# The projection of a cross-attention and ternary FFN kernel: h in two scaled f16 parts, weights in bf16

### Which function is being tuned?

```python
def layernorm(x): return (x - mean(x)) / sqrt(var(x) + 1e-5)

def ternary_quant(w, g=64):              # along rows of w, groups of 64
    w = w.astype(bfloat16); w_g = w.reshape(-1, g)
    scale = clip(mean(abs(w_g), axis=-1), 1e-8, None)
    return (clip(round(w_g / scale), -1, 1) * scale).reshape(w.shape)

def attention(Q, K, V):                  # (16, 128, 512) each
    score = sigmoid(einsum('bdn,bdm->bnm', Q, K) / sqrt(128))
    return einsum('bvn,bnm->bvm', V, score)

def ffn(x):                              # w_gate_up (4096, 512), w_proj (512, 2048), f32
    gate, up = split(einsum('bsd,hd->bsh', x, ternary_quant(w_gate_up)), 2)
    h = silu(gate) * up
    hn = h * rsqrt(mean(h * h, axis=-1) + 2**-23)
    return einsum('bsh,dh->bsd', hn, ternary_quant(w_proj))

x = x + attention(layernorm(x), ctx, ctx)
x = x + ffn(layernorm(x))                # out, f32 (16, 128, 512)
```

### Which lines change?

h is stored as two f16 parts instead of two f32r parts. Before it is split, each hidden row of h is multiplied by a power of two, `row_down`, and the row of the projection weights that meets it is multiplied by the inverse (up to a common factor of one half), `row_up`, so the weights can stay bf16. The power comes from a bound on the row: the sum of its group scales on the gate side times that on the up side, cut to its exponent. For that, ScalarE's DMA queue gathers two rows of `w_scale` for each of the 16 gate and up steps, one transposing DMA turns them, and eight small operations of VectorE make the factors. The eight casts of 1024 columns into `WpT` become 16 of 512, one for each chunk, in other places of the first block; the projection weights get a buffer of their own, `wp`, and are loaded in another order. `w_abs` and `w_scale` have four buffers of their own as before.

```diff
--- before.py
+++ after.py
@@ -19,6 +19,10 @@
 BF16_1E8 = 1.0011717677116394e-08
 LN_EPS = 1e-5
 RMS_EPS = 2.0 ** -23
+SCALE_FLOOR_SUM = 8 * 1.01e-8
+EXPONENT = 0x7F800000
+DOWN = 2.0 ** -13
+UP = 2.0 ** 12
 
 
 def wait(engine, semaphore, value):
@@ -40,6 +44,11 @@
     if isinstance(i, int):
         return tensor[:, i, :]
     return tensor[:, bass.ds(i, 1), :].rearrange("p a n -> p (a n)")
+def column(tensor, i):
+    return tensor[:, i:i + 1] if isinstance(i, int) else tensor[:, bass.ds(i, 1)]
 
 
 def xattn_ffn(nc, x, ctx, w_gate_up, w_proj, out):
@@ -62,7 +71,7 @@
                      11: (12, 13), 12: (14,), 13: (15,), 14: (16,), 15: (17, 18), 16: (19,)}
     STEP_OF_CHUNK = {1: 20, 4: 21, 6: 22, 9: 23}
     MAGNITUDES_AT = {2: 21, 5: 22, 7: 23}
-    CASTS_AT = {0: 0, 1: 1, 3: 2, 6: 3, 8: 4, 11: 5, 12: 6, 14: 7}
+    CASTS_AT = {6: (0, 1), 8: (2, 3), 9: (4, 5), 10: (6,), 11: (7,), 14: (8, 9, 10), 15: (11, 12, 13, 14, 15)}
     PASSES_OF_SLOT = (0, 0, 0, 6, 14, 23, 31, 40, 48, 57, 65, 72, 79, 86, 94, 102, 107)
     PASSES_OF_CHUNK = (109, 112, 114, 117, 119, 122, 125, 128, 130, 133, 136, 138, 141, 144)
     assert S == P and D == 512 and H == 4 * D and GU_STEPS == B
@@ -84,8 +93,15 @@
         normed = [sb(f"normed{i}", [P, D], F32) for i in range(2)]
         x2_parts = sb("x2_parts", [P, 2, D], F16)
         w_in = [sb(f"w_in{i}", [P, W_COLS], BF16) for i in range(2)]
-        w_abs = [sb(f"w_abs{i}", [P, W_COLS], BF16) for i in range(2)]
-        w_scale = [sb(f"w_scale{i}", [P, W_COLS], BF16) for i in range(2)]
+        w_abs = [sb(f"w_abs{i}", [P, W_COLS], BF16) for i in range(4)]
+        w_scale = [sb(f"w_scale{i}", [P, W_COLS], BF16) for i in range(4)]
+        wp = sb("wp", [P, 8, W_COLS], BF16)
+        group_scales = sb("group_scales", [2 * GU_STEPS, W_COLS], BF16)
+        row_group_scales = sb("row_group_scales", [P, 2, KD, GU_STEPS, 2], BF16)
+        row_sums = sb("row_sums", [P, 2, GU_STEPS], F32)
+        row_bound = sb("row_bound", [P, GU_STEPS], F32)
+        row_down = sb("row_down", [P, GU_STEPS], F32)
+        row_up = sb("row_up", [P, GU_STEPS], F32)
         w_diff = sb("w_diff", [P, W_COLS], BF16)
         ident = sb("ident", [P, P], F32)
         group_mean = sb("group_mean", [P, P], BF16)
@@ -112,14 +128,10 @@
             VT = [sb(f"VT{i}", [P, D], F32, phase1) for i in range(2)]
             x2_parts_early = [sb(f"x2_parts_early{i}", [P, 2, D], F16, phase1) for i in range(2)]
             x2_early = [sb(f"x2_early{i}", [P, D], F32, phase1) for i in range(2)]
-            sb("beside_h_lo", [P, 8, TOK], F32, phase1)
-            wp_early = [sb(f"wp_early{i}", [P, W_COLS], BF16, phase1) for i in range(4)]
-            w_abs += [sb(f"w_abs{i}", [P, W_COLS], BF16, phase1) for i in (2, 3)]
-            w_scale += [sb(f"w_scale{i}", [P, W_COLS], BF16, phase1) for i in (2, 3)]
         with ExitStack() as phase2:
-            h_hi = sb("h_hi", [P, HC, TOK], F32R, phase2)
-            h_lo = sb("h_lo", [P, HC, TOK], F32R, phase2)
-            WpT = sb("WpT", [P, HC, D], F32R, phase2)
+            h_hi = sb("h_hi", [P, HC, TOK], F16, phase2)
+            h_lo = sb("h_lo", [P, HC, TOK], F16, phase2)
+            WpT = sb("WpT", [P, HC, D], BF16, phase2)
             silu = [sb(f"silu{i}", [P, TOK], F32, phase2) for i in range(2)]
             h = [sb(f"h{i}", [P, TOK], F32, phase2) for i in range(2)]
             sq_acc = sb("sq_acc", [P, TOK], F32, phase2)
@@ -130,7 +142,6 @@
         w_bank = psum("w_bank", [P, 2, D], F32)
         attn_out, vt_bank = acc
         ss_bank = w_bank[:, 0, 0:TPB]
-        wp_turned = [t[:, :] for t in wp_early] + [x2T[:, TPB + i, :].bitcast(BF16) for i in range(4)]
         sq_sums = [sq_acc, normed[1]]
 
 
@@ -147,6 +158,8 @@
         wabs_ready, wsum_done, wscale_ready, w_step, w_quant, wp_ready = (
             sem("wabs_ready"), sem("wsum_done"), sem("wscale_ready"), sem("w_step"), sem("w_quant"), sem("wp_ready"))
         group_mean_made = sem("group_mean_made")
+        gathered = [sem(f"gathered{i}") for i in range(4)]
+        scales_turned, row_scaled, row_step = sem("scales_turned"), sem("row_scaled"), sem("row_step")
         sq_summed = [sem(f"sq_summed{i}") for i in range(2)]
         sq_joined = sem("sq_joined")
         s_stats2, var2_ready, rstd2_ready, x2_ready = sem("s_stats2"), sem("var2_ready"), sem("rstd2_ready"), sem("x2_ready")
@@ -181,7 +194,7 @@
 
             if n < GU_STEPS:
                 return WT[:, 2 * n:2 * n + 2, :].rearrange("p a n -> p (a n)")
-            return wp_turned[n - GU_STEPS]
+            return wp[:, n - GU_STEPS, :]
 
         def buffer_of(n):
 
@@ -230,6 +243,10 @@
                 load_ctx(b, b % 2)
                 if b >= LAST - 1:
                     turn_x2(b - (LAST - 1))
+            for i in range(4):
+                sp.wait_ge(gathered[i], 16 * (GU_STEPS // 4))
+            sp.dma_start_transpose(row_group_scales[:, :, :, :, :].rearrange("p t k n g -> p (t k) (n g)"),
+                                   group_scales[:, :]).then_inc(scales_turned, 16)
             turn(ATTENTION_STEPS - 1)
             turn_x2(TPB - 2)
             turn(ATTENTION_STEPS)
@@ -264,7 +281,7 @@
                 if n < GU_STEPS:
                     dst, src = w_in[n % 2][:, :].rearrange("p (t d) -> p t d", t=2), wg_rows[n]
                 else:
-                    dst, src = w_in[n % 2][:, :], wp_rows[n % 2, (n - GU_STEPS) // 2]
+                    dst, src = w_in[n % 2][:, :], wp_rows[(n - GU_STEPS) // 4, (n - GU_STEPS) % 4]
                 pool.dma_start(dst, src).then_inc(w_in_landed[n % 2], 16)
 
             def rstd_of(b, p):
@@ -385,13 +402,20 @@
                 nc.scalar.activation(w_scale[buffer_of(n)][:, :], w_bank[:, :, :].rearrange("p a n -> p (a n)"),
                                      ACT.Copy).then_inc(wscale_ready, 1)
 
-            def wp_out(i):
-
-                act.wait_ge(w_quant, GU_STEPS + i + 1)
-                j, f = i // 2, i % 2
-                dst = WpT[:, CPS * f:CPS * (f + 1), j * P:(j + 1) * P]
-                nc.scalar.activation(dst, turned(GU_STEPS + i).rearrange("p (c d) -> p c d", d=P),
-                                     ACT.Copy).then_inc(wp_ready, 1)
+            def gather_scales(n):
+                if n < GU_STEPS:
+                    act.wait_ge(wscale_ready, n + 1)
+                    act.dma_start(group_scales[2 * n:2 * n + 2, :],
+                                  w_scale[buffer_of(n)][0:P:GROUP, :]).then_inc(gathered[n % 4], 16)
+            def wp_out(c):
+                f, column = c // CPS, c % CPS * P
+                act.wait_ge(w_quant, GU_STEPS + (f + 1) * NJ)
+                nc.scalar.activation(WpT[:, c, :].rearrange("p (j d) -> p j d", d=P),
+                                     wp[:, f * NJ:(f + 1) * NJ, column:column + P],
+                                     ACT.Copy, scale=row_up[:, c:c + 1]).then_inc(wp_ready, 1)
 
             def x2_high(t, rows, parts):
                 act.wait_ge(x2_ready, t + 1)
@@ -418,10 +442,12 @@
                                          scale=float(S) ** -0.5).then_inc(sig_ready, 1)
                 if steps:
                     scale_out(steps[0])
+                    gather_scales(steps[0])
                 for n in STEPS_OF_SLOT.get(b + 1, ()):
                     magnitudes(n)
                 if len(steps) == 2:
                     scale_out(steps[1])
+                    gather_scales(steps[1])
 
             for b in range(B):
                 slot(b)
@@ -450,12 +476,15 @@
                             scale_out(STEP_OF_CHUNK[c - 1])
                         act.wait_ge(h_ready, g + 1 + FREE)
                         if first:
-                            nc.scalar.activation(row(h_hi, j * PER_J + cc), h[p][:, :], ACT.Copy).then_inc(hh_ready, 1)
+                            act.wait_ge(row_scaled, 2)
+                            nc.scalar.activation(row(h_hi, j * PER_J + cc), h[p][:, :], ACT.Copy,
+                                                 scale=row_down[:, c:c + 1]).then_inc(hh_ready, 1)
                         nc.scalar.activation(silu[p][:, :], h[p][:, :], ACT.Square).then_inc(sq_ready, 1)
                         if first and c in MAGNITUDES_AT:
                             magnitudes(MAGNITUDES_AT[c])
                         if first and c in CASTS_AT:
-                            wp_out(CASTS_AT[c])
+                            for i in CASTS_AT[c]:
+                                wp_out(i)
                         if cc == 1 and not first and not last:
                             x2_high((b + 1) * TPB + j, normed[0], x2_parts)
 
@@ -508,6 +537,8 @@
             def q_floor(n):
                 scale = w_scale[buffer_of(n)]
                 dve.wait_ge(wscale_ready, n + 1)
+                if n < GU_STEPS:
+                    dve.wait_ge(gathered[n % 4], 16 * (n // 4 + 1))
                 nc.vector.tensor_scalar(scale[:, :], scale[:, :], BF16_1E8, None, ALU.max).then_inc(w_step, 1)
 
```

(34 more changed lines are left out.)

### What does the profiler show before the change?

How to read it: one execution, slowest core, us unless ns; L and a number is a source line. 1 busy time by engine, 2 the same in 40 slices (tenths; PEclk the granted TensorE clock), 3 DMA queues, 4 the chain that set the end, 5 groups by cost and what they waited for, 6 DMA issues and landing times.

```text
span 479.5 us, 6355 instructions
## 1 busy us (share of the span) xinstructions
PE 472.9 (99%) x1938; PEld 260.3 (54%) x1946; DVE 271.6 (57%) x490; ACT 191.4 (40%) x268; POOL 163.2 (34%) x150
## 2 busy tenths in 40 slices
PE   8999999999999999999999999999999999999997
PEld 3444444444444445885444488644448864444785
DVE  4266999799977876333767621267672015555211
ACT  3666575757577866111434400134340003343100
POOL 2231313154312222432565720066663005454300
PEclk9999999999999999999999999999999999999999
DMA  7887869669883434232111000111101110000011
GB/s 173 166 170 149 170 148 184 127 141 163 133 145 81 73 68 83 49 87 67 22 22 22 19 24 24 44 23 22 22 0 22 44 44 2 0 0 0 0 45 44
DMA packets 56850, 33.79 MB, mean 70 GB/s; under 512 B 43648, under 2 KB 47744, under 8 KB 56832
## 3 DMA queue, kind: packets, MB, share of 16 engines
q1 hardware_dynamic: 49152, 23.08, 20.6%
q0 software_dynamic: 7680, 10.49, 14.1%
HBM read 20.97 MB, written 4.19 MB: 52 GB/s over the span
## 4 chain that ended last, share of the span: by engine, by line
PE 89%; DMA 6%; DVE 2%; SPq 1%; issue 1%; POOL 0%; DVEq 0%
PE pair L797 46%; PE acc L819 24%; PE acc L740 9%; PE pair L723 7%; DMA X<-x 4%; DMA w_in<-w_gate_up 2%; PE w_bank L731 2%; PE acc L714 1%; PE w_bank L831 1%; SPq L213 1%; DVE stats L484 0%; DVE X L505 0%; SPq L209 0%; POOL rstd L272 0%; DVE X L697 0%
## 5 line engine op out<-in xcount | busy, mean ns | idle before, releaser
L797 PE MATMUL pair<-x2T,WT 128*128 128x512 f16 (+1 forms) x1024 | 222.3, 379 | 0.1
L797 PEld LDWEIGHTS pair<-x2T,WT 128*128 (+1 forms) x1024 | 99.9, 98 | 121.2 <-issue 1.3
L329 POOL TENSOR_TENSOR sq_acc<-sq_acc,silu 128x512 f32<-128x512 f32 x48 | 79.5, 1657 | 124.4 <-ACT silu L454 124.4
L819 PE MATMUL acc<-WpT,h_hi 128*128 128x512 f32 x256 | 100.8, 394 | 0.0
L819 PE MATMUL acc<-WpT,h_lo 128*128 128x512 f32 x256 | 99.7, 390 | 0.0
L667 DVE TENSOR_TENSOR h<-silu,pair 128x512 f32<-128x512 f32 x64 | 44.0, 688 | 64.2 <-PE pair L797 53.8
L454 ACT ACTIVATE silu<-h 128x512 f32<-128x512 f32 x64 | 40.2, 628 | 82.1 <-DVE h L667 82.1
L446 ACT ACTIVATE silu<-pair 128x512 f32<-128x512 f32 x64 | 37.9, 592 | 85.1 <-PE pair L797 84.3
L740 PE MATMUL acc<-scores,VT 128*128 128x512 f32 x128 | 57.7, 593 | 1.0 <-DVE X L505 1.0
L723 PE MATMUL pair<-C,normed 128*128 128x512 f32 x128 | 57.8, 594 | 0.3 <-DVE normed L500 0.2
L679 DVE TENSOR_TENSOR h_lo<-h,h_hi 128x512 f32 (+1 forms) x64 | 52.7, 824 | 6.3 <-ACT h_hi L453 1.4
(11 more groups left out here) (61 smaller groups left out, 315.8 us busy)
## 6 DMA issues: line engine op xcount, KB each, us to landing
X<-x SPq DMA_DIRECT2D x16, 256.0 KB, 3.3
C<-ctx SPq DMA_DIRECT2D x16, 256.0 KB, 3.2
w_in<-w_gate_up POOLq DMA_DIRECT2D x16, 256.0 KB, 5.0
out<-X SPq DMA_DIRECT2D x16, 256.0 KB, 2.0
w_in<-w_proj POOLq DMA_DIRECT2D x8, 256.0 KB, 5.5
sq_acc<-silu POOLq DMA_DIRECT2D x8, 256.0 KB, 3.3
normed<-silu POOLq DMA_DIRECT2D x8, 256.0 KB, 3.3
WT<-w_in SPq DMA_TRANSPOSE x16, 3.2
```

Of the source, the lines that this page charges most:

```text
L329: nc.gpsimd.tensor_tensor(sq_acc[:, :], sq_acc[:, :], silu[cc % 2][:, :], ALU.add).then_inc(acc_ready, 1)
L797: last = nc.tensor.matmul(pair[p][:, side, :], w[:, k * P:(k + 1) * P], rows, start=(k == 0 and part == 0), stop=(k == KD - 1 and part == 1))
L819: last = nc.tensor.matmul(acc[u % 2][:, :], rows[:, c, u * P:(u + 1) * P], WpT[:, c, :], start=(c == 0 and part == 0), stop=(c == HC - 1 a ...
```

### How long did it take before?

| what | value |
|---|---|
| median of 3 executions | 480.14 us (479.78 to 480.5) |
| the profiled execution's own time | 481.36 us |
| its span | 479.5 us |
| PE busy | 472.9 us, 99% of the span |
| DVE, ACT, POOL busy | 271.6, 191.4, 163.2 us |
| granted clock of TensorE, mean | 1.0 of full speed |
| chain of waits: PE in lines 797 and 819 | 46% and 24% |
| chain of waits: PE in lines 740 and 723 | 9% and 7% |
| one context load (256 KB), issue to landing, median | 3.2 us |

### What happened to the run time?

Faster: a run takes 1.1% less time than it did.

| what | before | after |
|---|---|---|
| median, timed side by side | 480.32 us | 475.72 us (474.57 to 476.89) |
| ratio after to before | | 0.9894, 95% interval 0.9867 to 0.9920 |
| span of the profiled execution | 479.5 us | 473.1 us |
| its own time | 481.36 us | 474.93 us |

The kernel became faster by 1.06%, about 5.1 us of 480.3 us. The sum had been 5.3 us, and 475.72 us lies inside the range that was given.

A forecast was written before the change was run, and what follows sets the result against it. The prediction took TensorE, busy in 99% of the span, to bound the kernel. Its terms summed as 480.1 - 6.3 (faster projection matmuls) + 1.0 (first block) = 474.8 us, range 473.4 to 477.2 us.

The forecast's parts named there:

- The sum had been 5.3 us: Whole kernel: 6.3 us gained in the projection less 1.0 us lost in the first block, 480.1 to 474.8 us.
- the range that was given: Whole kernel: the forecast time lies between 473.4 and 477.2 us.
- 6.3 us: Projection, all four blocks: 512 matmuls on the path issue every 216 instead of 228 ns, 12 ns less each.
- the loads hide behind the matmuls: Projection: smaller h and shorter weight loads add nothing beyond the faster matmul rate.
- 1.0 us lost there: First block's end: three casts behind chunk 14 make row sums 0.8 us later, projection ends 0.4 us sooner.
- a slower kernel at 481.8 us: Attention: 16 gathers each land 1 us late, half of 16 us reaches TensorE; slower had chance 0.06.
- margin of 4.0 us: Attention: scales ready at 71.38 us, read by VectorE at 75.39 us; a two-row gather should land within that.
- Two microseconds of VectorE: Before the first block: row factors cost VectorE some 2 us of small operations, where it has slack.

### Why was the prediction right?

**The main cause.** The kernel is faster because the 512 projection matmuls, all in the chain of waits of the kernel before, where TensorE is busy 99% of the span, follow each other every 216.0 ns with f16 and bf16 operands instead of every 228.0 ns with f32r operands. With nothing but these types changed in the kernel before, 96 matmuls took 20.74 us instead of 21.89 us, the same as in the changed kernel, and the time had the ratio 0.9881 (0.9840 to 0.9921) to before. The changed kernel as a whole has 0.9894 (0.9867 to 0.9920).

**The size of the gain.** The prediction took the rate of the gate and up matmuls, which have the same shape and two-byte operands (55.27 us for 256, 215.9 ns each), as the rate that the projection would reach, and made 6.3 us of it; its own rows give 12.1 ns on each of 512 matmuls, so 6.2 us. It measured 1.15 us for 96 matmuls, so 6.1 us for 512, and three of the four blocks became 1.56 to 1.58 us shorter. The TensorE page of the Trainium skill ("TensorE: Matmul & The Clock Gate", section "Back-to-back issue gap") gives N/2.4 + 2.5 ns at full clock as the gap of an isolated matmul, which makes an estimate of 215.8 ns for 512 columns. By that rule the trace's 216.0 ns agree. The same section's 131 ns for a sustained stream of 512-column matmuls do not: no such stream in the chain of waits came under 215.8 ns each, at a granted clock of 0.999 in the mean, and the measurement decides.

**Why the shorter weight load adds nothing.** The prediction said that the loads hide behind the matmuls. The load did fall, from 188 to 99 ns, but with f32r operands and half of the stationary columns it fell to 134 ns while the matmuls kept 230.6 ns. So the slower rate comes with the f32r operands and not with the length of the load, as far as 134 ns shows it. Whether it is the moving or the stationary operand stays open: no run had a matmul with one operand of each kind.

**The loss in the first block.** The prediction counted 1.0 us lost there: behind chunk 14, the last but one, ScalarE makes three casts of the projection weights in place of one of twice the size, so the last square, GpSimd's sum and with it the row sums on TensorE come 0.8 us later, while the projection ahead of them ends 0.4 us sooner. TensorE's idle time there was 1.07 us, where it had none listed before. With these three casts given to VectorE it was 0.20 us, and the row sums came 7.27 us behind the first projection matmul instead of 8.14 us. So 0.87 us are the casts (0.8 was forecast). Another 0.3 us is there even with the types alone changed (7.20 us for a stretch whose matmuls take 6.91 us): GpSimd's sum had ended 0.12 us ahead of its reader before, and the projection now reaches that point 0.37 us sooner (6.91 instead of 7.28 us for its 32 matmuls). The last 0.07 us (7.27 less 7.20 us) come with the other new work, of which ScalarE's `h_hi` lies in that chain and takes 0.72 instead of 0.63 us; the forecast had put it at nothing. Together the row sums came 1.23 us late (8.14 less 6.91 us), a little more than the 1.0 us. The block as a whole shows 1.05 us, because the execution traced before had lost 0.26 us in this block ahead of its gate matmuls, which no other trace repeats.

**Attention.** Each of 16 small DMAs gathers two rows of the weight scales, and a pass of VectorE over the same scales has to wait for it. The prediction expected the gathers to land before VectorE needs them, and named a slower kernel at 481.8 us if they didn't (this leaves out its own 1.0 us of the first block; with it the sum is 482.8 us). TensorE lost nothing to them that the trace shows: in the whole of attention it waited for VectorE's `X` once, 0.4 us, as it did with the types alone changed and in the kernel with half of the stationary columns, neither of which has gathers. One gather was late for VectorE. In this timeline of the changed kernel the issue of the gather ends at 70.70 us and the pass that waits for it starts at 73.66 us with 0.76 us of idle time ahead of it:

```profile
69.17 1.02 ACT L402 ACTIVATE w_scale<-w_bank 128x1024 bf16<-128x1024 f32 x1
70.22 0.48 ACTq L409 DMA_DIRECT2D group_scales<-w_scale  x1
...
73.66 0.43 DVE L542 TENSOR_SCALAR w_scale<-w_scale 128x1024 bf16<-128x1024 bf16 x1 [0.76 <-ACT w_scale L402]
```

The profile names the releaser as ScalarE's `w_scale`. The one that ended last, at 73.57 us, belongs to the next weight step, though; the one that this pass reads had ended at 70.19 us. The other thing that this pass waits for is the gather, and the trace's packets decide it: the last packet of this gather ended at 73.24 us, 0.42 us ahead of the pass and 3.0 us behind its issue. For the 15 others the last packet ended 1.2 to 6.8 us ahead of the pass, and none of their passes has idle time ahead of it. So the prediction's margin of 4.0 us, read from one step of the kernel before, was thinner than it looked: without the wait this pass would have come at 72.90 us, 2.7 us behind its scales. The 1.2 us by which attention was shorter in the changed kernel's trace is no effect of the change: with the attention code left as it was, two more kernels had their last group sum at 133.56 and 131.46 us, on either side of the 132.67 us of before.

**The row factors.** Two microseconds of VectorE were expected, and the timeline of the changed kernel shows them between 133.85 and 135.45 us, 1.6 us. VectorE had work waiting on both sides, so they pushed its later work back, but TensorE has no wait for VectorE listed between there and the end of the block:

```profile
133.85 0.47 DVE L590 TENSOR_REDUCE row_sums<-row_group_scales 128x16 f32<-128x128 bf16 x2
...
135.28 0.17 DVE L605 TENSOR_SCALAR row_up<-row_up 128x16 f32<-128x16 f32 x1
135.36 0.68 DVE L534 TENSOR_TENSOR X<-X,acc 128x512 f32<-128x512 f32 x1
```

**The sum.** 6.1 us gained and 1.2 us lost in the first block make 4.9 us. The measured ratio of 0.9894 makes 5.1 us of 480.3 us, with 3.8 to 6.4 us inside the interval, so the times alone would bear a sum that is 1 us off either way; the terms stand on the traces. The 475.72 us came 0.9 us above the 474.8 us that were forecast, less than the 2.3 us between the fastest and the slowest of its four executions.

### What carries over to other kernels?

Where one engine is busy for the whole span, divide the time of a run of equal instructions in the chain of waits by their count, for each operand type; the mean duration of one instruction (394 and 379 ns here) hides the rate (228 and 216 ns). Then look at the side work that must arrive with the faster stream: here a sum that had been ready 0.12 us ahead of its reader took back a fifth of the gain, most of it through three casts put in front of the last link of its chain. Compare the traces stretch by stretch, and check a difference in a stretch whose code is the same against other executions before giving it a cause: attention alone varied by 2.1 us over three of them.

### What did the runs show of the hardware?

**VectorE and GpSimd stop each other, and the order of their starts matters.** `h_lo` on VectorE cost 1540 ns in the mean in the changed kernel and 824 ns before, and VectorE's busy time rose from 271.6 to 319.8 us, while GpSimd's additions into `sq_acc` fell from 1657 to 1291 ns. It isn't slower work: while GpSimd has no such addition running, in the first block, the same operation takes 0.75 us. Two pairs in a later block before, and one after:

```profile
229.06 1.33 POOL L329 TENSOR_TENSOR sq_acc<-sq_acc,silu 128x512 f32<-128x512 f32 x1 [1.08 <-ACT silu L454]
229.18 1.76 DVE L679 TENSOR_TENSOR h_lo<-h,h_hi 128x512 f32 x1
...
232.38 0.69 DVE L679 TENSOR_TENSOR h_lo<-h,h_hi 128x512 f32 x1
232.50 1.70 POOL L329 TENSOR_TENSOR sq_acc<-sq_acc,silu 128x512 f32<-128x512 f32 x1 [0.55 <-ACT silu L454]
```

```profile
230.78 1.83 DVE L735 SCALAR_TENSOR_TENSOR h_lo<-h,row_down,h_hi 128x512 f32 x1
230.80 1.26 POOL L346 TENSOR_TENSOR sq_acc<-sq_acc,silu 128x512 f32<-128x512 f32 x1 [0.43 <-ACT silu L482]
```

Before, whoever started 0.12 us ahead kept its time and the other took the wait. Of the 48 such pairs in that trace GpSimd led by 0.12 us in 8, and there VectorE took 1.76 us; in the other 40, 8 of them with starts within 0.01 us of each other, VectorE kept its 0.69 us. After, VectorE took 1.69 to 1.85 us in all 48, though in 32 of them its recorded start is up to 0.04 us ahead of GpSimd's. So recorded starts that close don't tell who wins, and the two operations of VectorE differ there; why is open. `h_hi` ahead of it takes 0.49 instead of 0.43 us on VectorE, which may be what lost the lead; with the types alone changed `h_lo` kept its 824 ns and the sum over VectorE its 271.6 us, so the new operations are the cause and the f16 output isn't. Which of the two operations it is was not tried. It cost nothing here, for VectorE is off the path. The page "SBUF — State Buffer" of the Trainium skill (section "Who interferes with whom") says that a VectorE instruction with two SBUF inputs contends with a GpSimd instruction that reads SBUF, that the shared pair of ports is an exclusive lock, and that the order of issue decides who blocks. By that rule the pairs that start 0.12 us apart agree; the 32 with close starts after neither bear it out nor speak against it, as the trace has the starts and not the order in which the two reached the port. The loser's time grew by 1.08 us (1.83 less 0.75), nearly the 1.26 us of the winner.

**An f32r weight load isn't proportional to its columns.** 128 columns took 188 ns and 64 took 134 ns, and the matmuls behind the shorter load followed each other 2.6 ns later and not sooner.
